# When the second chunk of NF4 lines waits for the next step's normalisations, weight rounding moves between exponentials, and a prologue runs on VectorE alone

## The chip, the cores and the metric

One core of one Trainium2 chip runs the whole program. The metric is the device time of one execution in microseconds. Lower is better.

## The reference

Two sequences of 1024 tokens, model width 512, float32. A grouped-query attention with a sliding window of 64 and a gated MLP whose weights are NF4-coded:

```python
x = x + attn(layernorm(x))      # 32 query heads, 8 key/value heads, head size 128
x = x + ffn(layernorm(x))       # silu(x Wg) * (x Wu), then Wd; inner width 1792

# attn: s = q k^T / sqrt(128), masked to j <= i and i - j < 64; p = softmax(s); o = p v; o wo^T
# ffn:  W = NF4_CODE[codes] * absmax per block of 64, for Wg, Wu (1792 x 512) and Wd (512 x 1792)
```

## The kernel before

Every product is made of three: each float32 matrix is split into a rounded part ("hi", float32r) and the rest ("lo"), and TensorE adds hi x hi, hi x lo and lo x hi. ScalarE or GpSimd makes a hi by a copy, and VectorE or GpSimd makes the lo by a subtraction.

The attention runs in 32 steps of 512 tokens. Two steps, one even and one odd, make an iteration: the two halves of a sequence for one key/value head and its four query heads. There are 16 iterations, 8 for each sequence. Each step works on four tiles j = 0 to 3:

- TensorE: scores 0 to 3 (L1281), with the last two output products of the step before between them; then the projections of the *next* step, in the order values, keys, query 0 to 3 (`project`: L1202 and L1203 use the rounded weights qkv_hi, and L1207, four matmuls at the end of each, uses qkv_lo); values(j), the product of probabilities and v (`ps_o`), is placed behind query 1, 2, 3 and behind outputs 0; outputs(k) multiplies with wo (`ps_r<-wo_hi`).
- VectorE: mask and maximum (`softmax`), reciprocal of the row sum (L918), transposes of blocks (`turn`, L931), pT_lo (the lo part of the transposed probabilities, L840), oT_lo, the residual sum (L997), and the second half of the NF4 decoding of the previous step's two chunks (`nf_least` L846 to L849, `nf_halves` L856 and L857, `nf_scaled` L863 and L867).
- ScalarE: the exponentials (`exps`, L661), the rounded parts (L565), copies of q and k.
- GpSimd: the normalisation of the probabilities (`normalise`, L484, four a step), the lo parts of the weights (`split_qkv` L439 with six pieces in an odd step, `split_wo` L447 with four in an even step), and the first half of the decoding, `nf_lines`: eight straight lines over a chunk of 128 x 256 codes, ten TENSOR_SCALAR instructions (L461 to L477). A step has two chunks.
- SyncE: all big transfers, in one order written by hand: codes, the transposed probabilities through DRAM and back, scales, the next weights (`w_raw`), and the decoded chunks out.

Each engine has its own list of instructions, in the order in which the code of its block is written, and semaphores alone order them across engines. Projection piece 0 is values, 1 keys, 2 to 5 the queries; L1202 waits for `qkv_rounded` of its piece and L1207 for `qkv_split`, only in an odd step, when the next step is an even one and has new weights. outputs(0) of an even step waits for all four `wo_split`. nf_least of the second chunk waits on VectorE for `nf_lines_done`. In the last step GpSimd has no chunk and no qkv, and splits the first FFN weights instead (`first_wf`).

The prologue loads x in tiles, normalises four of them (VectorE tiles 0 and 2, GpSimd 1 and 3), transposes them on TensorE into `ps_s` banks, two at a time, and starts the first projection when the fourth xnT_lo is there. TensorE repeats a transpose of the identity, 48 times at first and 10 times after each tile, to stay warm.

## Time and profile before

| | |
|---|---|
| median of 3 runs | 1620.76 us (1620.61 to 1621.88) |
| profiled execution | 1616.16 us, of which the span is 1614.3 us |
| mean granted TensorE clock | 0.996 of full |
| TensorE matmul busy | 1571.5 us (97%) |
| VectorE / ScalarE / GpSimd busy | 1104.5 / 652.7 / 816.8 us |

Busy times add up instructions that run on one engine; a matmul is pipelined, so a busy TensorE is not one at its peak. Times in rows count from the start of the span. A row of waits names the waiting engine and group and the work that ended the wait. An instruction's line is that of kernel.py before the change.

### The profile page before, as it was taken

Reading aid. Unit: us, or ns where it says so; the run is one execution under the profiler, and the core shown is the slowest. Engines: PE = TensorE matmul, PEld = TensorE weight load, DVE = VectorE, ACT = ScalarE, POOL = GpSimd, SP = SyncE. Lnnn points to the kernel's source line nnn. Section 1 sums busy time; section 2 is a strip of 40 time slices with the busy share of each in tenths; the row PEclk is TensorE's granted clock in tenths of the full one; section 3 lists DMA queues with packets and bytes.
Section 4 is the critical chain, followed back from the end, with each engine's and each line's share of the span. In section 5 each row is a group of like instructions: output and inputs, shape, how many; then the busy total and the mean of one; then the engine's idle time right before and its main releaser. Section 6 shows DMA issues by size and latency. Waiting matters only on the chain.

```text
span 1614.3 us, 26676 instructions
## 1 busy us (share of the span) xinstructions
PE 1571.5 (97%) x7864; PEld 1329.5 (82%) x7864; DVE 1104.5 (68%) x1992; ACT 652.7 (40%) x1815; POOL 816.8 (51%) x1234
## 2 busy tenths in 40 slices
PE   9998999999999999999999999997999999999999
PEld 8877888888888888888888888886778888888887
DVE  5677767777777878767777777777646685774333
ACT  3554545555454554545555455543411120110110
POOL 4646555564655546455665556654016575573200
PEclk9999999999999999999999999998999999999999
DMA  5444454444454444445444454444102121121002
GB/s 202 149 138 151 145 171 150 144 153 150 151 177 134 143 137 153 138 149 184 127 154 156 148 171 142 153 143 128 59 1 72 37 88 60 38 81 42 0 0 104
DMA packets 182162, 194.67 MB, mean 121 GB/s; under 512 B 20192, under 2 KB 147168, under 8 KB 178016
## 3 DMA queue, kind: packets, MB, share of 16 engines
q1 hardware_dynamic: 172896, 178.33, 33.6%
q10 hardware_dynamic: 9216, 15.73, 3.9%
q8 instruction: 23, 0.38, 0.1%
q14 instruction: 27, 0.22, 0.0%
HBM read 121.11 MB, written 57.15 MB: 110 GB/s over the span
## 4 chain that ended last, share of the span: by engine, by line
PE 35%; issue 20%; POOL 18%; SPq 10%; DMA 8%; DVE 8%; ACT 1%; POOLq 0%; ACTq 0%; DVEq 0%
PE ps_r L1157 11%; PE ps_o L1157 10%; PE ps_s L1157 9%; POOL probs L484 8%; SPq L289 7%; DMA w_ffn_dram<-nf_line 5%; POOL nf_line L468 4%; POOL qkv_lo L439 4%; DMA turn_dram<-turned 3%; SPq L251 1%; DVE pT_lo L840 1%; DVE turned L931 1%; PE ps_r L1202 1%; PE ps_r L1203 1%; PE ps_r L1207 1%
## 5 line engine op out<-in xcount | busy, mean ns | idle before, releaser
L1202 PE MATMUL ps_r<-xnT_hi,qkv_hi 128*128 128x512 f32 x768 | 303.1, 395 | 0.3 <-DVE xnT_lo L820 0.3
L1203 PE MATMUL ps_r<-xnT_lo,qkv_hi 128*128 128x512 f32 x768 | 299.2, 390 | 0.0
L661 ACT ACTIVATE probs<-probs,negmax 128x128 f32<-128x128 f32 x512 | 199.0, 392 | 126.6 <-DVE negmax L910 126.6
L484 POOL TENSOR_TENSOR probs<-probs,rsum 128x512 f32<-128x512 f32 x128 | 133.5, 1043 | 181.1 <-DVE rsum L918 179.1
L1207 PE MATMUL ps_r<-xnT_hi,qkv_lo 128*128 128x512 f32 x768 | 205.4, 389 | 0.0
L1157 PE MATMUL ps_r<-wo_hi,oT_hi 128*128 128x512 f32 x512 | 205.1, 401 | 0.0
L468 POOL TENSOR_SCALAR nf_line<-nf_line 128x256 f32<-128x256 f32 x420 | 191.4, 456 | 26.2
L1157 PE MATMUL ps_r<-wo_lo,oT_hi 128*128 128x512 f32 x512 | 199.6, 390 | 0.0
L1157 PE MATMUL ps_r<-wo_hi,oT_lo 128*128 128x512 f32 x512 | 199.5, 390 | 0.0
L763 ACT ACTIVATE silu_g<-ps_s 128x512 f32<-128x512 f32 x56 | 33.5, 599 | 341.2 <-PE ps_s L1157 341.2
L461 POOL TENSOR_SCALAR nf_line<-nf_q 128x256 f32<-128x256 int32 x84 | 35.9, 428 | 266.4 <-issue 190.0
L1207 PEld LDWEIGHTS ps_r<-xnT_hi,qkv_lo 128*128 128x128 f32 x768 | 144.1, 188 | 30.1
L931 DVE STREAM_TRANSPOSE turned<-probs 128x512 f32<-128x512 f32 x128 | 90.3, 706 | 113.5 <-POOL probs L484 113.3
L1202 PEld LDWEIGHTS ps_r<-xnT_hi,qkv_hi 128*128 128x128 f32 x768 | 144.3, 188 | 27.3 <-DVE xnT_lo L820 0.6
L1203 PEld LDWEIGHTS ps_r<-xnT_lo,qkv_hi 128*128 128x128 f32 x768 | 144.3, 188 | 26.5
L565 ACT ACTIVATE pT_hi<-pT_lo 128x512 fp32r<-128x512 f32 x128 | 80.8, 631 | 159.7 <-DMA pT_lo<-turn_dram 159.4
L840 DVE TENSOR_TENSOR pT_lo<-pT_lo,pT_hi 128x512 fp32r<-128x512 f32 x128 | 121.5, 950 | 30.2 <-ACT pT_hi L565 29.2
L1281 PEld LDWEIGHTS ps_s<-kT,qT 128*128 128x128 f32 x1024 | 128.7, 191 | 8.9 <-ACT qT L606 1.1
L493 POOL TENSOR_SCALAR qkv_hi<-w_raw 128x512 fp32r<-128x512 f32 x42 | 28.8, 685 | 211.0 <-PE ps_r L1157 132.4
L1281 PE MATMUL ps_s<-kT,qT 128*128 128x128 f32 x1024 | 129.8, 275 | 0.8 <-ACT qT L606 0.7
L439 POOL TENSOR_TENSOR qkv_lo<-w_raw,qkv_hi 128x512 fp32r<-128x512 f32 x96 | 122.3, 1295 | 0.5
L1100 DVE TENSOR_TENSOR resid<-ps_o,resid 128x512 f32<-128x512 f32 x112 | 77.4, 691 | 65.8 <-PE ps_o L1157 65.2
(94 smaller groups left out, 3535.4 us busy)
## 6 DMA issues: line engine op xcount, KB each, us to landing
turn_dram<-turned SPq DMA_DIRECT2D x160, 256.0 KB, 2.0
pT_lo<-turn_dram SPq DMA_DIRECT2D x512, 64.0 KB, 2.0
w_raw<-w_qkv_dram SPq DMA_DIRECT2D x15, 1536.0 KB, 6.7
w_raw<-w_o_dram SPq DMA_DIRECT2D x16, 1024.0 KB, 5.3
vshift<-vtile ACTq DMA_DIRECT2D x48, 256.0 KB, 3.6
nf_q<-codes_dram SPq DMA_DIRECT2D x84, 128.0 KB, 2.5
nf_am<-absmax_dram SPq DMA_DIRECT2D x168, 64.0 KB, 2.7
w_ffn_dram<-nf_line SPq DMA_DIRECT2D x84, 128.0 KB, 1.8
```

The lines of the kernel that those rows point to most:

```text
L289: sp.dma_start(land[32 * k:32 * k + 32].rearrange("p (b x) -> p b x", b=4), source[k]).then_inc(sem(done), 16)
L439: pool.tensor_tensor(qkv_lo[:, cols], w_raw[:, cols], qkv_hi[:, cols].bitcast(F32), ALU.subtract).then_inc(sem("qkv_split"), 1)
L468: last = pool.tensor_scalar(L[j], {0: q, 7: L[3], 8: L[7]}[shift], slope, intercept, ALU.mult, ALU.add)
L484: pool.tensor_tensor(p, p, rsum[:, j, :, None].broadcast_to([P, 4, P]), ALU.mult).then_inc(sem("normalised"), 1)
L661: last = act.activation(probs[:, j, t, :], probs[:, j, t, :], ACT.Exp, bias=negmax[:, j % 2, t:t + 1], accum_out=rowsum[:, j, t:t + 1])
L840: return dve.tensor_tensor(lo, ps, hi.bitcast(F32), ALU.subtract)
L931: dve.transpose(turned_out(j % 2), probs[:, j].rearrange("p t k -> p (t k)")).then_inc(sem("p_turned"), 1)
L1157: last = pe.matmul(ps, s, m, start=(a == 0), stop=(a == n - 1))
L1202: pe.matmul(ps, part(qkv_hi, k), xnT_hi[:, k, toks], start=(k == 0), stop=False)
L1203: pe.matmul(ps, part(qkv_hi, k), xnT_lo[:, k, toks], start=False, stop=False)
L1207: last = pe.matmul(ps, part(qkv_lo, k), xnT_hi[:, k, toks], start=False, stop=(k == KC - 1))
L1281: last = pe.matmul(ps_s[j % 2][:, at:at + P], qT[:, g, 2 * j + b].rearrange("p h q -> p (h q)"), kT[:, u, keys], start=True, stop=True)
```

## The change

Five things move. On GpSimd, `nf_lines` of an even step's second chunk moves from before the odd step's normalisations to behind them and before the last two of `split_qkv`; that of an odd step moves behind the next even step's normalisations and before `split_wo`; pieces 0 to 3 of `split_qkv` stand together behind normalisation 1; and the last step's `first_wf` stands behind all four normalisations. On ScalarE, `round_qkv` of pieces 0 to 3 moves from the end of the even step to between the second and third group of exponentials of the odd one. On SyncE, the load of the second chunk's codes moves behind the load of the weights. In the prologue, VectorE makes all four first normalisations, tiles 2 and 3 are transposed into the banks of `ps_o`, the warm-up shrinks, and the first values projection gets an order of its own that leaves the products with xnT_lo to the end. The move of `nf_scaled` behind `point("query0")` changes the order only where extra work hangs on that point.

```diff
-WARM_UP = 48
-WARM_BETWEEN = 10
+WARM_UP = 18
+WARM_BETWEEN = 3
...
+        def first_banks(t):
+            return ps_o if t in (2, 3) else ps_s
...
                 if nf:
                     load_codes(i, c, 0)
-                    load_codes(i, c, 1)
...
                 if load is not None:
                     load()
+                if nf:
+                    load_codes(i, c, 1)
                 if nf_before:
                     nf_store(i, c, -1)
...
                 c = 2 * it
                 for j in range(4):
                     normalise(i, c, j)
+                if i is not None or it:
+                    nf_lines(i, c - 1, 1)
                 split_wo(i, it)
                 if nf:
                     nf_lines(i, c, 0)
-                    nf_lines(i, c, 1)
                 normalise(i, c + 1, 0)
-                if nf:
-                    split_qkv(i, it + 1, 0, 1)
                 normalise(i, c + 1, 1)
                 if nf:
-                    split_qkv(i, it + 1, 1, 4)
-                else:
-                    first_wf(0, 2)
+                    split_qkv(i, it + 1, 0, 4)
                 normalise(i, c + 1, 2)
-                if not nf:
-                    first_wf(2, 4)
                 normalise(i, c + 1, 3)
                 if nf:
+                    nf_lines(i, c, 1)
                     split_qkv(i, it + 1, 4, 6)
                     nf_lines(i, c + 1, 0)
-                    nf_lines(i, c + 1, 1)
-
-            first_normalise(1)
-            first_normalise(3)
+                else:
+                    first_wf(0, 4)
...
-                for j in range(4):
-                    exps(j)
+                exps(0)
+                exps(1)
+                if not even and ahead:
+                    round_qkv(i, c // 2 + 1, 0, 4)
+                exps(2)
+                exps(3)
...
-                    if even and (i is not None or c + 2 < STEPS):
-                        round_qkv(i, c // 2 + 1, 0, 4)
...
                 pT(1)
+                point("query0")
                 chunk(0, nf_scaled)
-                point("query0")
...
             normalise1(0)
             rstds(1, 2, 2)
+            normalise1(1)
...
             normalise1(2)
             rstds(3, 4, 4)
+            normalise1(3)
...
+            def first_values():
+                pe.wait_ge(sem("qkv_split"), 1)
+                pe.wait_ge(sem("xnT_rounded"), 4)
+                ps = ps_r[v_bank(0)][:]
+                w = [slice(k * HD, k * HD + HD) for k in range(KC)]
+                for k in range(KC):
+                    pe.matmul(ps, qkv_hi[:, w[k]], xnT_hi[:, k, 0:STEP], start=(k == 0), stop=False)
+                    pe.matmul(ps, qkv_lo[:, w[k]], xnT_hi[:, k, 0:STEP], start=False, stop=False)
+                pe.wait_ge(sem("xnT_split"), 4)
+                for k in range(KC):
+                    last = pe.matmul(ps, qkv_hi[:, w[k]], xnT_lo[:, k, 0:STEP], start=False, stop=(k == KC - 1))
+                last.then_inc(sem("proj_ready"), 1)
...
-            values_of(None, 0)
+            first_values()
```

GpSimd's list before the change, from the second chunk of the first even step to the odd step's last weight subtraction (L461 to L477 are a chunk's lines, L484 a normalisation, L439 the lo part of a piece of qkv):

```order
L461 TENSOR_SCALAR nf_line<-nf_q 128x256
L462 TENSOR_SCALAR nf_line<-nf_q 128x256
L468 TENSOR_SCALAR nf_line<-nf_q 128x256
L468 TENSOR_SCALAR nf_line<-nf_line 128x256 x5
L477 TENSOR_SCALAR nf_line<-nf_line 128x256 x2
L484 TENSOR_TENSOR probs<-probs,rsum 128x512
L439 TENSOR_TENSOR qkv_lo<-w_raw,qkv_hi 128x512
L484 TENSOR_TENSOR probs<-probs,rsum 128x512
L439 TENSOR_TENSOR qkv_lo<-w_raw,qkv_hi 128x512 x3
L484 TENSOR_TENSOR probs<-probs,rsum 128x512 x2
L439 TENSOR_TENSOR qkv_lo<-w_raw,qkv_hi 128x512 x2
```

The same place in GpSimd's list of the changed kernel, whose line numbers are a little lower (L482 is the normalisation, L437 the lo part, L459 to L475 the lines):

```order
L482 TENSOR_TENSOR probs<-probs,rsum 128x512 x2
L437 TENSOR_TENSOR qkv_lo<-w_raw,qkv_hi 128x512 x4
L482 TENSOR_TENSOR probs<-probs,rsum 128x512 x2
L459 TENSOR_SCALAR nf_line<-nf_q 128x256
L460 TENSOR_SCALAR nf_line<-nf_q 128x256
L466 TENSOR_SCALAR nf_line<-nf_q 128x256
L466 TENSOR_SCALAR nf_line<-nf_line 128x256 x5
L475 TENSOR_SCALAR nf_line<-nf_line 128x256 x2
L437 TENSOR_TENSOR qkv_lo<-w_raw,qkv_hi 128x512 x2
```

The chunk's ten instructions have moved from ahead of the four normalisations to between the last of them and the last two subtractions.

GpSimd's list of the changed kernel in the loop, from an even step's fourth normalisation to the first of the four subtractions of wo (L445; ISA and REGISTER_ALU only set registers):

```order
L482 TENSOR_TENSOR probs<-probs,rsum 128x512
L451 ISA
L454 REGISTER_ALU
L459 TENSOR_SCALAR nf_line<-nf_q 128x256
L460 TENSOR_SCALAR nf_line<-nf_q 128x256
L461 REGISTER_ALU
L466 TENSOR_SCALAR nf_line<-nf_q 128x256
L466 TENSOR_SCALAR nf_line<-nf_line 128x256 x5
L470 ISA
L475 TENSOR_SCALAR nf_line<-nf_line 128x256 x2
L444 REGISTER_ALU
L445 TENSOR_TENSOR wo_lo<-w_raw,wo_hi 128x512
```

Before the change the normalisation and the first subtraction of wo stood next to each other; a chunk's lines have moved in between.

ScalarE's list around the first odd step's exponentials before the change:

```order
L565 ACTIVATE qkv_hi<-w_raw 128x512 x4
L661 ACTIVATE probs,rowsum<-probs,negmax 128x128 x16
L565 ACTIVATE qkv_hi<-w_raw 128x512 x2
L565 ACTIVATE kT<-ps_r 128x64
L565 ACTIVATE kT<-ps_r 128x512
```

And in the changed kernel, where L559 is the copy and L655 the exponential:

```order
L655 ACTIVATE probs,rowsum<-probs,negmax 128x128 x8
L559 ACTIVATE qkv_hi<-w_raw 128x512 x4
L655 ACTIVATE probs,rowsum<-probs,negmax 128x128 x8
L559 ACTIVATE qkv_hi<-w_raw 128x512 x2
L559 ACTIVATE kT<-ps_r 128x64
L559 ACTIVATE kT<-ps_r 128x512
```

The four roundings have moved from ahead of all sixteen exponentials to the middle of them.

## Rows read from the trace of the kernel before

**Rows 1.** The page, engines: busy us (share of the span) x instructions.

```profile
PE 1571.5 (97%) x7864; PEld 1329.5 (82%) x7864; DVE 1104.5 (68%) x1992; ACT 652.7 (40%) x1815; POOL 816.8 (51%) x1234
```

**Rows 2.** The waits of TensorE, whole run: total us, times, longest.

```profile
PE ps_o L1157 <- DVE pT_lo L840: 17.9, 20, 2.9
PE ps_s L1172 <- DVE xn L814: 16.3, 5, 9.9
```

**Rows 3.** The timeline of GpSimd, an odd step: start us, duration us, group [idle before].

```profile
413.13 0.41 POOL L461 TENSOR_SCALAR nf_line<-nf_q 128x256 f32<-128x256 int32 x1 [3.80 <-issue]
...
417.17 0.88 POOL L477 TENSOR_SCALAR nf_line<-nf_line 128x256 f32<-128x256 f32 x2 [0.19 <-POOL nf_line L468]
...
428.48 1.04 POOL L484 TENSOR_TENSOR probs<-probs,rsum 128x512 f32<-128x512 f32 x1 [2.31 <-DVE rsum L918]
429.48 2.54 POOL L439 TENSOR_TENSOR qkv_lo<-w_raw,qkv_hi 128x512 fp32r<-128x512 f32 x2
```

**Rows 4.** The timeline of VectorE, the same odd step.

```profile
416.69 0.18 DVE L918 RECIPROCAL rsum<-rowsum 128x4 f32<-128x4 f32 x1 [0.82 <-ACT probs L661]
...
418.99 0.17 DVE L918 RECIPROCAL rsum<-rowsum 128x4 f32<-128x4 f32 x1
...
430.88 1.69 DVE L840 TENSOR_TENSOR pT_lo<-pT_lo,pT_hi 128x512 fp32r<-128x512 f32 x1
```

**Rows 5.** The timeline of TensorE, the same odd step.

```profile
431.08 1.07 PE L1207 MATMUL ps_r<-xnT_hi,qkv_lo 128*128 128x512 f32 x4
432.82 0.36 PE L1157 MATMUL ps_o<-pT_hi,vshift 128*128 128x256 f32 x1 [0.67 <-DVE pT_lo L840]
...
435.44 1.07 PE L1207 MATMUL ps_r<-xnT_hi,qkv_lo 128*128 128x512 f32 x4
436.35 0.28 PE L1157 MATMUL ps_o<-pT_hi,vshift 128*128 128x256 f32 x1
```

**Rows 6.** The timeline of GpSimd, the even step behind it.

```profile
462.14 5.67 POOL L447 TENSOR_TENSOR wo_lo<-w_raw,wo_hi 128x512 fp32r<-128x512 f32 x4
471.89 0.41 POOL L461 TENSOR_SCALAR nf_line<-nf_q 128x256 f32<-128x256 int32 x1 [4.08 <-DMA w_ffn_dram<-nf_line]
...
476.67 0.88 POOL L477 TENSOR_SCALAR nf_line<-nf_line 128x256 f32<-128x256 f32 x2 [0.19 <-POOL nf_line L468]
```

**Rows 7.** The timeline of VectorE, the same even step.

```profile
465.15 1.51 DVE L856 TENSOR_TENSOR nf_line<-nf_line 128x256 f32<-128x256 f32 x1
466.58 1.51 DVE L857 TENSOR_TENSOR nf_line<-nf_line 128x256 f32<-128x256 f32 x1
...
469.40 0.68 DVE L840 TENSOR_TENSOR oT_lo<-ps_o,oT_hi 128x512 fp32r<-128x512 f32 x1
```

**Rows 8.** VectorE groups, whole run: ns of one, min/median/max.

```profile
L840 DVE TENSOR_TENSOR pT_lo<-pT_lo,pT_hi x128: 677/690/1795, 50.2 to 1136.1; 128x512 fp32r<-128x512 f32 x128
...
L848 DVE SCALAR_TENSOR_TENSOR nf_line<-nf_line x84: 415/419/617, 82.2 to 1453.6; 128x256 f32<-128x256 f32 x84
```

**Rows 9.** The timeline of TensorE, two even steps.

```profile
123.23 0.36 PE L1157 MATMUL ps_o<-pT_hi,vshift 128*128 128x256 f32 x1 [1.32 <-DVE pT_lo L840]
...
473.48 0.28 PE L1157 MATMUL ps_o<-pT_hi,vshift 128*128 128x256 f32 x1
...
474.19 0.40 PE L1157 MATMUL ps_r<-wo_hi,oT_hi 128*128 128x512 f32 x1
```

**Rows 10.** The timeline of ScalarE, the even step.

```profile
467.59 0.60 ACT L565 ACTIVATE oT_hi<-ps_o 128x512 fp32r<-128x512 f32 x1 [0.19 <-PE ps_o L1157]
```

**Rows 11.** The prologue: timelines of GpSimd and TensorE, and a transfer.

```profile
11.58 2.08 POOL L422 TENSOR_SCALAR xn<-resid,meanvar,rstd 128x512 f32<-128x512 f32 x1 [3.44 <-DVE rstd L807]
...
15.79 0.50 PE L1202 MATMUL ps_r<-xnT_hi,qkv_hi 128*128 128x512 f32 x1 [0.32 <-DVE xnT_lo L820]
...
w_raw<-w_qkv_dram SPq DMA_DIRECT2D x1, 512.0 KB, 6.3
```

**Rows 12.** The last step: timelines of TensorE and VectorE.

```profile
1126.15 1.12 PE L1172 MATMUL ps_s<-ident,xn 128*128 128x128 f32 x4 [9.89 <-DVE xn L814]
...
1123.33 0.71 DVE L931 STREAM_TRANSPOSE turned<-probs 128x512 f32<-128x512 f32 x1 [4.10 <-POOL probs L484]
```

More of the change, by code:

```diff
@@ L416, in waits_end @@
                 pool.sem_inc(sem("pool_waits"), 1)
-            def first_normalise(t):
-                pool.wait_ge(sem("rstd_ready"), t + 1)
-                if t >= 2:
-                    pool.wait_ge(sem("xnT_ready"), t - 1)
-                pool.tensor_scalar(xn[:, t % 2, :], resid[:, t, :], meanvar[:, t, 0:1], rstd[:, t:t + 1],
-                                   ALU.subtract, ALU.mult).then_inc(sem("first_xn_ready"), 1)
             def split_qkv(i, it, at, to):
@@ L580, in norm1_hi @@
             def norm1_hi(t):
-                norm_hi(t, xnT_hi, ps_s, t % SEQ_TILES)
+                norm_hi(t, xnT_hi, first_banks(t), t % SEQ_TILES)
             def norm2_hi(t):
@@ L828, in norm1_lo @@
             def norm1_lo(t):
-                norm_lo(t, xnT_lo, xnT_hi, ps_s, t % SEQ_TILES)
+                norm_lo(t, xnT_lo, xnT_hi, first_banks(t), t % SEQ_TILES)
             def normalise2(t):
@@ L1161, in transposes @@
             def transposes(n, ps):
-                if n in (1, 3):
-                    pe.wait_ge(sem("first_xn_ready"), (n + 1) // 2)
-                else:
-                    pe.wait_ge(sem("xn_ready"), n // 2 + 1 if n < 4 else n - 1)
-                if n >= 2:
-                    pe.wait_ge(sem("xnT_split"), n - 1)
+                pe.wait_ge(sem("xn_ready"), n + 1)
+                if n >= 4:
+                    pe.wait_ge(sem("xnT_split"), n - 1 if n >= 6 else n - 3)
                 for k in range(KC):
@@ L1178, in tile1 @@
                     pe.wait_ge(sem("masked"), 4 * (2 * N_KV - 2 + (t - SEQ_TILES) // 4) + 3 + t % 2)
-                transposes(t, ps_s)
+                transposes(t, first_banks(t))
             def tile2(t):
```

## The prediction, made before the changed kernel ran

> **What bounds the kernel now.** The page's engine line first: TensorE is busy 97% of the span, GpSimd 51%, VectorE 68% [rows 1]. So time is won or lost only where TensorE stands still, and the view to read next is what it waits for [rows 2]: 17.9 us in 20 waits for pT_lo, the small half of the transposed probabilities, and 16.3 us in 5 waits for the normalised x. All other engines have slack. The question is what the new order does to the moments at which they hand over to TensorE. I read one odd step (scores near 413 to 420 us) and the even step behind it; the other loop iterations repeat them.
>
> In the odd step GpSimd is in a queue of its own making [rows 3]: the chunk's lines end at 418.05 and the first normalisation comes only then, though its reciprocal has been there since 416.87 [rows 4]; subtractions of the weights (L439, 1.27 us each, 2.54 for two) stand between the normalisations. The fourth normalisation ends at 429.52 and the last two subtractions run until 432.02. VectorE's pT_lo then takes 1.69 us where its median over the run is 0.69 [rows 4, 8], because GpSimd's TENSOR_TENSOR runs beside it, and TensorE starts the first product of values at 432.82. It could have started at 431.99: four L1207 matmuls take 0.91 us of issue (435.44 to 436.35), and the group ahead began at 431.08 [rows 5]. The printed wait of 0.67 is 0.16 short of that 0.83, as the end of a matmul is modelled.
>
> **The change, part by part.** All in terms of these two steps.
>
> *Odd step, what goes away.* With the chunk's lines gone from in front, normalisation 0 starts at about 416.9, normalisation 1 at 419.2 (its reciprocal ends at 419.16 [rows 4]). ScalarE rounds four weight pieces ahead of its exponentials now and between the second and third group of them then. I cost that at nothing: the third group's sums are wanted by a reciprocal that VectorE comes to only after the fourth softmax, and if that cover were gone, each piece would cost the 0.6 us of such a copy ([rows 10] has one of the same size). GpSimd then does four subtractions in a row, 419.2 + 1.04 + 4 x 1.27 = 425.3, so normalisation 2 is about where it is now, and normalisation 3 starts at 428.6 (428.48 now) and ends at 429.7. pT_lo starts at 431.0 and, as only TENSOR_SCALAR of 0.41 us run beside it, takes about 0.75: TensorE finds it ready at 432.0. The wait for values 0 is gone.
>
> *Odd step, what comes.* Behind normalisation 3 GpSimd now has the ten instructions of the second chunk's lines ahead of the last two subtractions. The ten take 4.92 us when VectorE does nothing from SBUF (413.13 to 418.05 [rows 3]) and 5.66 us beside VectorE's work (471.89 to 477.55 [rows 6]); in the new place pT_lo 0 and 1 and four NF4 operations run beside them, so I take 5.7. They end at 429.75 + 5.7 = 435.45, and the subtraction of piece 4 at 436.8. Query 2 needs that piece: its last four matmuls (L1207) began at 435.44, 2.62 us behind values 0 [rows 5], so they would be due at 431.99 + 2.62 = 434.6 and start at about 437.0. **A wait of 2.4 us takes the place of 0.83.** Bounds: 1.5 us (lines in 4.92 us) to 2.7 us (VectorE takes the port first). Piece 5, due 3.4 us later, is in time. VectorE's next NF4 group, which wants the lines from 435.2, collides with the two subtractions and makes pT_lo 2 some 2 us late, but it hides in the same wait.
>
> *Even step.* Now the four subtractions of wo (L447) follow the normalisations at once, 462.14 to 467.81, and VectorE pays three times, for pT_lo 0 as in the odd step and with 1.51 us for each of two NF4 operations [rows 6, 7]. TensorE has slack there. With the lines of the odd step's second chunk in front, L447 runs from 462.25 + 5.7 = 467.95 to about 473.5. VectorE's oT_lo 0 hangs on ScalarE's copy, done at 468.19 [rows 10], and ends at 468.9; its next four NF4 operations take 0.42 us each now [rows 8]. Beside L447 each waits for the GpSimd instruction that is under way, and the rows of 465.15 and 466.58 show the beat: one per 1.43 us. So 469.5, 471.0, 472.4, 473.8, then pT_lo 2 at 474.4 and values 2 at 474.7, where TensorE comes for it at 473.48 [rows 9]. **A new wait of 1.2 us**; wo's last piece, done at 473.5, is due at 474.19 and 1.2 later with the wait. Bounds: 0 (if two of the four do not collide, next sentence) to 1.6.
>
> Two of the four are SCALAR_TENSOR_TENSOR, and no row shows one beside a GpSimd TENSOR_TENSOR. What the trace shows is the longest of L848, 617 ns against a median of 419 [rows 8], so something holds it up too, and a TENSOR_TENSOR with one input in PSUM that keeps its 0.68 us [rows 7]. So I let all four collide. If the two were exempt, the wait would be 0 and the sum 20 us less. The Trainium skill (SBUF — State Buffer, section Who interferes with whom) says that a VectorE instruction with two SBUF inputs contends with a GpSimd instruction that reads SBUF, whatever its name; by that rule all four collide and the wait is the 1.2 us, which the 1.51 us of the TENSOR_TENSOR rows agree with.
>
> *SyncE's queue.* The second codes load moves behind the weights' load. It waits for lines that are done (435.5 and 468.0) before the queue comes there (about 441 and 474), and its data is wanted 20 us later: nothing. The weights' load itself waits for the last wo subtraction, 473.5, just in time.
>
> *VectorE-only prologue.* TensorE's first projection starts at 15.79, when the fourth xnT_lo is done [rows 11]. GpSimd's second normalisation starts at 11.58 and takes 2.08 us, and GpSimd's weight split stands behind it. A VectorE operation over 512 columns takes 0.7 us at most [rows 7], so with all four there tile 1 is ready at 6.7, tiles 2 and 3 by 9.7 and four xnT_lo by 12.4; the weights land 6.3 us after their issue [rows 11], so the first split is done by 11. The first values product needs only the rounded half and starts at 11.0: 4.8 us earlier, and the steps behind hang on TensorE and VectorE, which both shift. I take 4.3, as the shorter warm-up leaves gaps of about 1 us, and the granted clock might come later; that is not to be read from this trace. Bounds 2.5 and 4.8.
>
> *Last step.* Normalisation 2 and 3 no longer stand behind the FFN's first splits. The wait of 9.89 us [rows 12] hangs on turn 3 at 1123.33, which waits for normalisation 3. Without the splits of two pieces in each gap turn 3 could come about 3.7 us earlier (two pairs of a rounding and a subtraction, 0.6 and 1.3 us by the sizes of [rows 3, 10]); but the splits then run beside xn and pT_lo and cost VectorE some 1.7. I take 2 us, bounds 1 and 4.
>
> *Sum.* Of the 17.9 us, the four waits outside odd steps (steps 0, 2, 18, 31; that of step 2, 1.32 us, stands in [rows 9]) are about 4.9, so 13.0 us in 16 waits go, and 16 x 0.16 of modelled tail: -15.6. Odd steps: 15 x 2.4 = +36.0. Even steps: 15 x 1.2 = +18.0, and steps 2 and 18, whose chain is already 1.3 us late and now reaches values 2 with that, +2. Some of the other waits for xn, 16.3 less 9.9 us [rows 2], lie in steps 14 and 15 and overlap the new ones: -3. Prologue -4.3, last step -2. Together +31.1 us. The profiled execution took 1616.2 us (1.9 around its span); the median of the three runs shown is 1620.8, 4.6 above it, and I add the sum to the median: **1652 us**.
>
> **Rivals.**
> 1. *Only the odd wait comes.* The even step's operations slip between the subtractions or the two SCALAR_TENSOR_TENSOR do not collide: 31.1 - 20 = +11, 1632 us.
> 2. *Only the even wait comes.* Piece 4 in time would need the lines done by 433.3, in 3.6 us, under every row of theirs: -15.6 + 20 - 1.5 - 6.3, about 1617 us.
> 3. *Faster: GpSimd's normalisations stop being late and the rest has room.* The waits go and none comes: 1620.8 - 15.6 - 6.3, 1599 us. For it: GpSimd is idle 2.31 us before normalisation 3 and 4.08 us before the lines of an even step [rows 3, 6]. It decides if normalisation 3 ends 2.4 us earlier than I have it (427.3), that is, if normalisation 2 did not stand behind four subtractions. The new order keeps it behind all four, against it.
> 4. *Knock-on.* VectorE gets the port first each time and wo's last piece passes 475.4, the weights' load behind it slips too: 1668 us.
>
> **How the numbers follow.** Chances: both waits 0.62, only odd 0.14, only even 0.04, neither 0.10, knock-on 0.10. The likeliest gives 1652, its own range by the bounds (odd 1.5 to 2.7, even 0.6 to 1.6) 1630 to 1664. The range for 8 in 10 leaves out rivals 2 and 3 and the worst of 4: 1622 to 1670. A measurement tells 0.2% (3.2 us) from no change; faster: rival 3 and part of 2, 0.13; same 0.04; slower 0.83.
>
> **What would show it.** In the changed profile: TensorE's waits for pT_lo in odd steps gone; a new wait of L1207's counterpart on qkv_lo, some 15 of about 2.4 us; waits for pT_lo at values 2 of even steps, about 1.2 us; GpSimd's last two subtractions of an odd step 5.7 us behind its fourth normalisation; the first projection near 11 us. I am wrong if TensorE's idle time on qkv_lo is under 10 us in total, or if pT_lo 2 ends before values 1 does.

## The result, and the profile after

| | before | changed |
|---|---|---|
| median of the runs on one chip | 1620.68 us (1617.89 to 1621.88, 4 runs) | 1656.49 us (1655.87 to 1658.22, 4 runs) |
| profiled execution, its span | 1616.16 us, 1614.3 us | 1658.22 us, 1656.6 us |
| mean granted clock | 0.996 | 0.990 |

The ratio is 1.0225, with a 95% interval of 1.0212 to 1.0238: slower by 36 us. The two profiled executions are 42.1 us apart, so the sums below, which are made from traces, have that to explain.

The engine line of the page first, which answers to [rows 1].

```profile
PE 1583.3 (96%) x7806; PEld 1329.6 (80%) x7806; DVE 1167.9 (70%) x1994; ACT 655.0 (40%) x1815; POOL 853.4 (52%) x1232
```

VectorE and GpSimd are busy 63 and 37 us longer, with nearly the same number of instructions. That is a first sign that instructions on these two stretch each other. What TensorE waits for (total, times, longest), beside [rows 2]:

```profile
PE ps_r L1200 <- POOL qkv_lo L437: 32.7, 14, 2.5
PE ps_o L1154 <- DVE pT_lo L836: 22.7, 17, 2.5
PE ps_s L1165 <- DVE xn L810: 8.4, 6, 6.0
```

The first row is new. The second has the name of a row of before and another content: of its 17 waits 14 are at values 2 of even steps, where the kernel before has none. Its waits in steps 2 and 18, of 1.32 us ([rows 9]) and 1.38 us, stood at values 0 and are gone. An odd step, GpSimd's timeline (beside [rows 3]):

```profile
441.21 1.04 POOL L482 TENSOR_TENSOR probs<-probs,rsum 128x512 f32<-128x512 f32 x1 [2.31 <-DVE rsum L914]
442.33 0.41 POOL L459 TENSOR_SCALAR nf_line<-nf_q 128x256 f32<-128x256 int32 x1
...
443.88 3.15 POOL L466 TENSOR_SCALAR nf_line<-nf_line 128x256 f32<-128x256 f32 x5
447.22 0.87 POOL L475 TENSOR_SCALAR nf_line<-nf_line 128x256 f32<-128x256 f32 x2 [0.19 <-POOL nf_line L466]
448.17 2.93 POOL L437 TENSOR_TENSOR qkv_lo<-w_raw,qkv_hi 128x512 fp32r<-128x512 f32 x2
```

and TensorE's in the same step (beside [rows 5]):

```profile
444.62 0.34 PE L1154 MATMUL ps_o<-pT_hi,vshift 128*128 128x256 f32 x1
...
447.01 0.39 PE L1196 MATMUL ps_r<-xnT_lo,qkv_hi 128*128 128x512 f32 x1
449.72 1.19 PE L1200 MATMUL ps_r<-xnT_hi,qkv_lo 128*128 128x512 f32 x4 [2.32 <-POOL qkv_lo L437]
```

Read them together. The fourth normalisation ends at 442.25, the chunk's lines take from 442.33 to 448.09, and the first of the two subtractions ends at 449.67. TensorE's four matmuls with that piece begin at 449.72. They were due 0.23 us behind 447.01, so the real wait is 2.48 us, of which the row prints 2.32. Values 0, at 444.62, waits for nothing any more. The even step behind it, GpSimd, VectorE and TensorE (beside [rows 6, 7, 9]):

```profile
475.60 1.04 POOL L482 TENSOR_TENSOR probs<-probs,rsum 128x512 f32<-128x512 f32 x1 [2.32 <-DVE rsum L914]
...
482.57 5.60 POOL L445 TENSOR_TENSOR wo_lo<-w_raw,wo_hi 128x512 fp32r<-128x512 f32 x4
```

```profile
482.68 0.69 DVE L836 TENSOR_TENSOR oT_lo<-ps_o,oT_hi 128x512 fp32r<-128x512 f32 x1 [0.99 <-ACT oT_hi L559]
483.29 0.86 DVE L842 SCALAR_TENSOR_TENSOR nf_line<-nf_line 128x256 f32<-128x256 f32 x1
484.07 1.51 DVE L843 TENSOR_TENSOR nf_line<-nf_line 128x256 f32<-128x256 f32 x1
485.50 1.52 DVE L844 SCALAR_TENSOR_TENSOR nf_line<-nf_line 128x256 f32<-128x256 f32 x1
486.95 1.51 DVE L845 TENSOR_TENSOR nf_line<-nf_line 128x256 f32<-128x256 f32 x1
488.38 0.88 DVE L836 TENSOR_TENSOR pT_lo<-pT_lo,pT_hi 128x512 fp32r<-128x512 f32 x1
```

```profile
489.31 0.39 PE L1154 MATMUL ps_o<-pT_hi,vshift 128*128 128x256 f32 x1 [1.21 <-DVE pT_lo L836]
```

The four subtractions of wo stand from 482.57 to 488.17, and VectorE's four NF4 operations, which took 0.38 to 0.42 us each ([rows 8] has one), take 0.86, 1.51, 1.52 and 1.51. Then pT_lo 2 is late and values 2 waits 1.21 us.

One thing was not expected at all. The next view gives stretches of TensorE: from and to, length, busy time and instructions, granted clock, DMA share, GB/s.

```profile
87.50:90.70 3.20, 3.20 (x12) 0.50 0.49 144
162.60:165.90 3.30, 3.30 (x12) 0.51 0.40 117
667.70:671.00 3.30, 3.30 (x11) 0.50 0.34 101
708.70:712.00 3.30, 3.30 (x11) 0.50 0.86 286
742.80:746.10 3.30, 3.30 (x12) 0.50 0.47 142
```

Five times the granted clock was at the lower of its two levels (0.50, 1.2 GHz) for 3.4 us, each time from the end of a wait of 2.2 to 2.5 us to 1.3 us behind it; four of the waits are for qkv_lo and one, at 708.62, is for pT_lo. The trace of before has no such short fall outside the last step.

### The profile page after: what moved, and what is told of

Read it like the earlier page. It is cut to its first block, busy times and chain, and to the rows that moved or that the text cites. A ratio compares the mean times of both kernels' runs of the same rounds, so it can differ in the third digit from the quotient of the medians.

```text
span 1656.6 us, 26600 instructions
## 1 busy us (share of the span) xinstructions
PE 1583.3 (96%) x7806; PEld 1329.6 (80%) x7806; DVE 1167.9 (70%) x1994; ACT 655.0 (40%) x1815; POOL 853.4 (52%) x1232
## 3 DMA queue, kind: packets, MB, share of 16 engines
q1 hardware_dynamic: 172896, 178.33, 32.7%
## 4 chain that ended last, share of the span: by engine, by line
PE 33%; issue 28%; POOL 24%; SPq 6%; DMA 5%; DVE 3%; ACT 1%; POOLq 0%; ACTq 0%; DVEq 0%
PE ps_r L1154 11%; PE ps_o L1154 10%; PE ps_s L1154 9%; POOL probs L482 7%; POOL qkv_lo L437 6%; POOL nf_line L466 5%; SPq L293 5%; DMA turn_dram<-turned 4%; POOL wo_lo L445 4%; DVE turned L927 1%; POOL nf_line L459 1%; POOL nf_line L460 1%; POOL nf_line L475 1%; SPq L273 1%; PE ps_r L1200 1%
## 5 line engine op out<-in xcount | busy, mean ns | idle before, releaser
L482 POOL TENSOR_TENSOR probs<-probs,rsum 128x512 f32<-128x512 f32 x128 | 133.1, 1040 | 432.4 <-DVE rsum L914 432.4
L655 ACT ACTIVATE probs<-probs,negmax 128x128 f32<-128x128 f32 x512 | 198.7, 390 | 158.1 <-DVE negmax L906 158.0
L1200 PE MATMUL ps_r<-xnT_hi,qkv_lo 128*128 128x512 f32 x764 | 207.2, 393 | 32.7 <-POOL qkv_lo L437 32.7
L466 POOL TENSOR_SCALAR nf_line<-nf_line 128x256 f32<-128x256 f32 x420 | 218.5, 520 | 26.3
L559 ACT ACTIVATE pT_hi<-pT_lo 128x512 fp32r<-128x512 f32 x128 | 80.7, 630 | 148.6 <-DMA pT_lo<-turn_dram 148.6
L993 DVE TENSOR_TENSOR resid<-ps_r,resid 128x512 f32<-128x512 f32 x128 | 87.9, 687 | 67.8 <-PE ps_r L1154 66.3
L437 POOL TENSOR_TENSOR qkv_lo<-w_raw,qkv_hi 128x512 fp32r<-128x512 f32 x96 | 126.7, 1346 | 1.7
L559 ACT ACTIVATE oT_hi<-ps_o 128x512 fp32r<-128x512 f32 x128 | 76.6, 598 | 117.3 <-PE ps_o L1154 112.6
```

What stands on the lines that cost most here:

```text
L437: pool.tensor_tensor(qkv_lo[:, cols], w_raw[:, cols], qkv_hi[:, cols].bitcast(F32), ALU.subtract).then_inc(sem("qkv_split"), 1)
L466: last = pool.tensor_scalar(L[j], {0: q, 7: L[3], 8: L[7]}[shift], slope, intercept, ALU.mult, ALU.add)
L482: pool.tensor_tensor(p, p, rsum[:, j, :, None].broadcast_to([P, 4, P]), ALU.mult).then_inc(sem("normalised"), 1)
L559: return act.activation(out_, in_, ACT.Copy)
L655: last = act.activation(probs[:, j, t, :], probs[:, j, t, :], ACT.Exp, bias=negmax[:, j % 2, t:t + 1], accum_out=rowsum[:, j, t:t + 1])
L993: dve.tensor_tensor(r, ps_r[o_bank(c, k)][:], r, ALU.add).then_inc(sem("out_added"), 1)
```

## The experiments

Times are medians, with the ratio to the kernel before and its 95% interval; the kernel before was run beside each set (1619.61, 1620.49 and 1620.42 us).

### What makes piece 4 late

**Qkv first.** Only in the odd step, the two subtractions go ahead of the chunk's lines.

```diff
                 if nf:
-                    nf_lines(i, c, 1)
                     split_qkv(i, it + 1, 4, 6)
+                    nf_lines(i, c, 1)
                     nf_lines(i, c + 1, 0)
```

> The changed kernel with GpSimd's last two weight subtractions of an odd step ahead of the even step's second chunk of lines, nothing else. Theory (the wait on qkv_lo is only the chunk's ten instructions in front of piece 4): TensorE's 14 waits of 2.3 us on qkv_lo vanish; pT_lo 0 meets the subtractions again and costs 0.6 to 0.9 us in odd steps; the lines are now late for VectorE's next NF4 group, 0 to 0.5 us at values 2; the even steps' waits of 1.2 us stay. Together 1635 us (1628 to 1642). Rival (the subtractions are late because VectorE's operations hold them up at the port, wherever they stand): under 5 us better than the changed kernel, 1652 or more.

Measured: 1643.56 us, ratio 1.0152 (1.0137 to 1.0167), expected 1635. The waits of TensorE:

```profile
PE ps_o L1154 <- DVE pT_lo L836: 39.5, 44, 2.8
PE ps_s L1165 <- DVE xn L810: 9.3, 6, 6.0
```

No wait for qkv_lo is left: it did come from the lines in front. But three waits for pT_lo stand in each iteration now: 1.20 us at values 2 of the even step, and 0.77 and 0.40 us at values 0 and 2 of the odd one. The subtractions run beside pT_lo 0 again, as before the change. The expectation had the last of the three at 0 to 0.5 us; it came at the upper end of that, and both of the new waits cost their unprinted 0.16 us besides.

### What makes the even step's pT_lo 2 late

**NF4 operations later.** VectorE's `nf_least` of the second chunk goes behind pT_lo 2 and oT_lo 1.

```diff
                 point("query1")
-                chunk(1, nf_least)
                 pT(2)
                 oT(1)
+                chunk(1, nf_least)
                 point("query2")
```

> The changed kernel with VectorE's first NF4 operations of the second chunk behind pT_lo 2 and oT_lo 1 instead of ahead of them. Theory (four of them are held up beside GpSimd's wo subtractions, and pT_lo 2 stands behind them): the even steps' waits of 1.2 us for pT_lo at values 2 vanish, at most 0.3 us comes at values 3; the odd steps' waits on qkv_lo stay or shrink by 0.2 us; 1638 us (1632 to 1644). Rival (pT_lo 2 is late by its own collision and by the chain ahead of it): the waits move to values 3 or stay, 1652 or more.

Measured: 1664.38 us, ratio 1.0284 (1.0268 to 1.03). My expectation of 1638 missed, and the rival held. Waits:

```profile
PE ps_r L1200 <- POOL qkv_lo L437: 34.0, 14, 2.6
PE ps_o L1154 <- DVE pT_lo L836: 17.7, 22, 1.3
PE ps_s L1165 <- DVE xn L810: 9.1, 6, 6.0
PE ps_r L1154 <- POOL wo_lo L445: 3.2, 2, 1.7
```

At 496.56 values 3 waits 1.17 us, where values 2 had waited 1.21. VectorE in front of it:

```profile
490.58 0.41 DVE L842 SCALAR_TENSOR_TENSOR nf_line<-nf_line 128x256 f32<-128x256 f32 x1
490.91 1.51 DVE L843 TENSOR_TENSOR nf_line<-nf_line 128x256 f32<-128x256 f32 x1
...
495.62 0.88 DVE L836 TENSOR_TENSOR pT_lo<-pT_lo,pT_hi 128x512 fp32r<-128x512 f32 x1
```

Moving the four operations out of one pT_lo's way puts them, with four more, into the way of the next. The clock also had eight short falls in this run (mean 0.987).

**Both.** The two edits above together.

> Both edits of the two kernels before this one. Theory (the two waits are independent and add up): 1608 to 1618 us, with pT_lo 0 of odd steps the one wait left, 0.6 to 0.9 us each, so no slower than the kernel before the change. Rival (removing one wait uncovers others behind it): 1625 or more.

Measured: 1628.64 us, ratio 1.0058 (1.0043 to 1.0074). The rival held here too: waits for pT_lo of 28.7 us in 30, steadily 1.17 at values 3 of even steps and 0.77 at values 0 of odd ones. Compared with the two alone it is the fastest of the three, and it has no short fall of the clock.

### One part undone

**Even part undone.** The odd step's second lines return to the end of their step; wo's subtractions follow the normalisations directly.

```diff
                 for j in range(4):
                     normalise(i, c, j)
-                if i is not None or it:
-                    nf_lines(i, c - 1, 1)
                 split_wo(i, it)
...
                     nf_lines(i, c + 1, 0)
+                    nf_lines(i, c + 1, 1)
```

> The changed kernel with one part undone: the second chunk's lines of an odd step stand again at the end of their own step, so the subtractions of wo follow the normalisations of the even step directly; those of the even step stay behind the odd step's normalisations. Theory (each placing of the lines has a wait of its own): the waits of TensorE for pT_lo at values 2 of even steps (1.2 us each, 2.4 in steps 2 and 18) vanish, the 14 waits for qkv_lo of 2.5 us stay as they are. 22.7 us less than the changed kernel's 1656: 1634 us, range 1628 to 1642. Rival (the even wait comes from VectorE being late through the whole iteration, whichever part makes it late): the waits for pT_lo stay and the time is 1650 us or more.

Measured: 1650.14 us, ratio 1.0185 (1.017 to 1.0199), where 1634 was expected. The waits are what the theory said:

```profile
PE ps_r L1199 <- POOL qkv_lo L437: 33.1, 14, 2.5
PE ps_s L1164 <- DVE xn L809: 10.1, 7, 6.0
PE ps_o L1153 <- DVE pT_lo L835: 3.6, 6, 1.3
```

19 us of waiting for pT_lo are gone and only 6 us of time. The missing part is in the clock, whose mean is 0.983 in the profiled execution and 0.980 to 0.981 in the three others (0.990 to 0.992 with the changed kernel). TensorE around the wait of one odd step:

```profile
441.94 0.40 PE L1194 MATMUL ps_r<-xnT_hi,qkv_hi 128*128 128x512 f32 x1
...
444.89 1.47 PE L1199 MATMUL ps_r<-xnT_hi,qkv_lo 128*128 128x512 f32 x4 [2.32 <-POOL qkv_lo L437]
...
447.44 0.63 PE L1194 MATMUL ps_r<-xnT_hi,qkv_hi 128*128 128x512 f32 x1
447.87 0.63 PE L1195 MATMUL ps_r<-xnT_lo,qkv_hi 128*128 128x512 f32 x1
```

Starts of matmuls are 0.43 us apart at 447.44, where they are 0.23 apart elsewhere. And the stretches, columns as above:

```profile
302.40:305.70 3.30, 3.30 (x12) 0.50 0.45 137
374.00:377.40 3.40, 3.40 (x12) 0.51 0.42 128
445.70:449.00 3.30, 3.30 (x12) 0.50 0.44 134
517.40:520.70 3.30, 3.30 (x12) 0.50 0.43 131
```

The same fall comes eleven times in the span, at most once an iteration, each time behind a wait for qkv_lo; three of the 14 such waits have none behind them. Whether it really is the wait is tried below.

**Odd part undone.** The even step's second lines return ahead of the odd step's normalisations.

```diff
                     nf_lines(i, c, 0)
+                    nf_lines(i, c, 1)
                 normalise(i, c + 1, 0)
...
                 normalise(i, c + 1, 3)
                 if nf:
-                    nf_lines(i, c, 1)
                     split_qkv(i, it + 1, 4, 6)
```

> The changed kernel with the other part undone: the second chunk's lines of an even step stand again ahead of the odd step's normalisations, and the last two subtractions of qkv follow the fourth normalisation directly; those of the odd step stay behind the next even step's normalisations. Theory: the 14 waits for qkv_lo (32.7 us) vanish, a wait of about 0.8 us for pT_lo at values 0 of odd steps returns in 15 steps (+12), the 1.2 us at values 2 of even steps stay: 1656 - 33 + 12 = 1635 us, range 1628 to 1642; with the undoing of the even part the two effects should add to about the changed kernel's loss. Rival (the lines ahead of the normalisations now delay the four subtractions in a row and piece 3 or 4 is late instead): waits for qkv_lo stay over 10 us in sum and the time is over 1645 us.

Measured: 1632.28 us, ratio 1.0072 (1.0057 to 1.0087), expected 1635. Waits for qkv_lo are gone, and the pT_lo row holds both kinds:

```profile
PE ps_o L1154 <- DVE pT_lo L836: 34.9, 31, 2.8
```

with 1.22 us at values 2 of the even step (478.49) and 0.78 at values 0 of the odd one (436.46). Undoing the even part saved 6.4 us and undoing the odd part 24.2, together 30.6 of the 35.8 us by which the changed kernel is slower than the one before. No run undoes both, and the clock has 11 short falls in the one, 2 in the other and 5 in the changed kernel, so the two do not simply add up.

### Does standing still let the clock fall?

**Filled wait.** The kernel with the even part undone, and eight more matmuls that do nothing ahead of the piece that waits.

```diff
+                if piece == 4 and c % 2 == 0 and (i is not None or c >= 2):
+                    for _ in range(8):
+                        pe.matmul(ps, part(qkv_hi, 0), xnT_hi[:, 0, toks], start=True, stop=True)
                 for k in range(KC):
```

> The run with the even part undone (1650.1 us), and TensorE repeats eight times the first matmul of the projection piece whose last four matmuls wait 2.5 us for qkv_lo, in every even step's piece 4 (8 x 0.23 = 1.8 us of added work, which is thrown away as the next matmul starts the bank anew). In the profile of that run the granted clock was at its lower level for 3.4 us eleven times, each once per iteration and 0.5 to 8 us behind that wait. Theory (standing still for 2.5 us is what makes the clock fall, and that ate what the vanished pT_lo waits gave): with the wait cut to about 0.7 us the clock does not fall in the loops and 11 x 1.7 = 19 us come back, although TensorE has more to do: 1631 us, range 1628 to 1640. Rival (the clock falls for the engines' whole activity, or the time was lost otherwise): it falls as often and the time stays at 1648 to 1652 us, or more by added work.

Measured: 1633.44 us, ratio 1.0074 (1.0056 to 1.0092). With more work the kernel is 16.7 us faster than without. Against the run with the even part undone, TensorE from 222 to 1130 us (ten of the eleven falls lie there; columns: length, busy, clock, DMA share, GB/s), first the kernel with the filled wait, then the one without:

```profile
222.00:1130.00 908.00, 899.43 (x4665) 1.00 0.46 148
```

```profile
222.00:1130.00 908.00, 877.15 (x4481) 0.98 0.46 145
```

None of the eleven falls is left in the loops. The wait itself, 33.1 us before, is 7.3 us, since the added matmuls stand in it. So without the long wait no fall came, and a fall cost about 1.5 us: with each iteration where one is gone TensorE is 1.5 us further ahead of the kernel without the filling. The Trainium skill (TensorE: Matmul & The Clock Gate, HAM oscillation — how this bites in real kernels) tells of a kernel whose repeated waits let the clock fall once per repetition. The eleven falls at 0.50 here are of that kind, though not every repetition has one, and the waits ahead of them, 2.3 to 2.5 us, are shorter than the 3 to 5 us of that kernel.

**Filled wait in the changed kernel.** The same eight matmuls in the changed kernel.

> The changed kernel (1656.5 us) with the same eight repeated matmuls ahead of the projection piece that waits for qkv_lo, 1.8 us of added work in a wait of 2.5. Theory: of its five short falls of the clock those behind the qkv_lo wait go, up to 5 x 1.7 = 8.5 us: 1649 us, range 1646 to 1655; the wait for qkv_lo falls from 2.3 to 0.5 us each and the one at values 2 of even steps stays 1.2. Rival: no difference, 1656 us, or slower by the added work.

Measured: 1656.78 us, ratio 1.0223 (1.0207 to 1.024); the changed kernel has 1.0225. The expected 7 us did not come. Two short falls remain instead of five; the four behind a wait for qkv_lo are gone, and each gave back 1.2 to 1.6 us. But one that wasn't there came at 127.7 us, and in step 15, where no wait for qkv_lo stood, the eight matmuls cost their whole 1.9 us. What remains of the gain, 1.3 us between the profiled executions, is too small for the interval.

**Filled waits in the last step.** On top of the kernel "with room" below, transposes of the identity ahead of the transposes that wait for xn.

```diff
-                "keys": [(tile2, 0), (tile2, 1)], "query0": [(tile2, 2)], "query1": [(tile2, 3)],
-                "query2": [(tile2, 4), (tile2, 5)], "query3": [(tile2, 6), (tile2, 7)]})
+                "keys": [(tile2, 0), (tile2, 1)], "query0": [(warm, 45), (tile2, 2)],
+                "query1": [(warm, 4), (tile2, 3)],
+                "query2": [(warm, 5), (tile2, 4), (warm, 5), (tile2, 5)],
+                "query3": [(warm, 5), (tile2, 6), (warm, 3), (tile2, 7)]})
```

> The run with room (1610.6 us), and in the last attention step TensorE repeats transposes of the identity (45, then 4, 5, 5, 5 and 3) ahead of the transposes of the second normalisation that it waits for (6.0 us for the first, then 0.6 to 0.8 each), as the prologue does. Theory (the two falls of the clock in the last step, 17 us in sum, come from these waits, and its matmuls then take 0.21 us each where 0.12 is usual): the clock stays up there and 3 to 6 us come back: 1606 us, range 1603 to 1609. Rival (VectorE and GpSimd set the time of that step, TensorE's clock is hidden): 1609 to 1612 us.

Measured: 1610.57 us, ratio 0.9943 (0.9927 to 0.9959), against 0.994 without the filling: no difference in the medians, the rival. The clock did stay up. First the kernel with the filling, then without (columns: length; PE, PEld, DVE, ACT, POOL busy; clock; DMA):

```profile
1105.00:1140.00 35.00, 29.25 (x192) 25.51 (x191) 28.20 (x47) 15.77 (x39) 16.43 (x16) 1.00 0.38 121
```

```profile
1105.00:1140.00 35.00, 24.58 (x118) 20.63 (x117) 27.56 (x44) 14.94 (x40) 16.80 (x16) 0.76 0.38 121
```

In that stretch VectorE is busy 28 of 35 us, and TensorE's longer matmuls lie mostly in its waits. The two traces do differ: from values 3 of step 30 to values 3 of step 31 it is 35.46 us with the filling (1096.40 to 1131.86) and 37.68 without (1097.02 to 1134.70). These 2.2 us are less than the medians can tell, whose intervals reach about 2.6 us to either side. The 17 us at the lower clock thus cost some 2 us in the last step, where five times 3.4 us cost 7.5 in the loops of the changed kernel.

### The prologue alone, and a version with room

**Prologue only.** The kernel before with the new prologue and nothing else.

```diff
+            normalise1(1)
...
+            normalise1(3)
...
-            first_normalise(1)
-            first_normalise(3)
...
-            values_of(None, 0)
+            first_values()
```

> The kernel before with the new prologue alone. Theory: the first projection starts at 11.1 us instead of 15.8, and 1.2 us are given back at values 0 of step 0, so 3.4 us less, 1617.3 us (ratio 0.998). Rival (the gain of the prologue is given back in the first iteration, whose chains hang on loads): no difference.

Measured: 1613.71 us, ratio 0.9965 (0.9951 to 0.9979). The first projection starts at 11.34, values 0 of step 0 at 47.11 where the trace of before has 51.58. Its profiled execution took 1615.81 us, which is no gain over the 1616.16 of before: three short falls of the clock and steady waits that differ by tenths gave the 4.5 us back in that one execution. The medians, six runs against eleven, do show the gain.

**Room.** From the prologue-only kernel, all lines stay where they were before the change; the subtractions of qkv stand as four between normalisations 1 and 2, one between 2 and 3, and one behind; the chunk's store goes ahead of the weights' load; `first_wf` and `round_qkv` stand as in the change.

```diff
                 normalise(i, c + 1, 1)
-                    split_qkv(i, it + 1, 1, 4)
+                    split_qkv(i, it + 1, 0, 4)
                 normalise(i, c + 1, 2)
+                    split_qkv(i, it + 1, 4, 5)
                 normalise(i, c + 1, 3)
-                    split_qkv(i, it + 1, 4, 6)
+                    split_qkv(i, it + 1, 5, 6)
```

> The kernel before with the new prologue and the four roundings between the exponentials, and on GpSimd only two things moved: both chunks' lines of the odd step's place stay ahead of its normalisations, but the subtractions stand as four between normalisations 1 and 2, one between 2 and 3, one behind 3, so that at most one subtraction runs beside pT_lo 0; the store of the decoded chunk goes ahead of the weights' load. Theory (VectorE loses 1.1 us for each TENSOR_TENSOR of GpSimd that runs beside one of its own with two inputs from SBUF, and it is the number of those in front of the first pT_lo of a step that decides): the wait at values 0 of odd steps falls from 0.8 to 0.4 or less, no other wait comes, 1603 us, range 1598 to 1610. Rival (normalisation 0, made late by the lines, moves all that follows, and the fifth subtraction makes normalisation 3 late): the wait is 0.8 or more, 1614 us or more.

Measured: 1610.59 us, ratio 0.994 (0.9925 to 0.9955), the fastest of all kernels here with the one above, and faster than before and after. It missed its 1603. The waits:

```profile
PE ps_o L1154 <- DVE pT_lo L835: 11.8, 21, 1.6
```

The iteration is no shorter than before (68.3 us). Values 0 of the odd step is late by 0.29 us instead of some 0.8, but values 3 has a wait of 0.26 (436.83), as turn 3 stands nearer to values 0 than it did. What it gains over the prologue alone is 3 us, with intervals that just overlap, and 4.7 us between the two spans. In the traces that lies mostly in steps 1, 3 and 19: the kernel with the prologue alone waits there 1.82, 1.82 and 2.20 us for pT_lo at values 0 (82.97, 155.74, 714.54), and the clock falls behind the first and the third of them. Here the first is 0.58 us (82.32) and the other two are gone.

**Reciprocal first.** As before, with VectorE's fourth reciprocal ahead of the four NF4 operations.

```diff
-                chunk(0, nf_least)
                 recip(3)
+                chunk(0, nf_least)
                 turn(3)
```

> As the run before it, and VectorE makes the fourth reciprocal ahead of the first four NF4 operations instead of behind them, so that GpSimd's fourth normalisation and the subtraction behind it start about 1 us earlier and end before pT_lo 0 begins. Theory: the waits for pT_lo in steady odd steps vanish; 1597 us, range 1592 to 1605. Rival (the fourth normalisation waits for GpSimd's subtraction, not for the reciprocal): no difference from the run before it.

Measured: 1630.35 us, ratio 1.0063 (1.005 to 1.0076), 20 us slower than with the two lines the other way round, where I expected 6 faster and my rival no difference: both wrong. VectorE in an even step:

```profile
461.77 0.13 DVE L913 RECIPROCAL rsum<-rowsum 128x4 f32<-128x4 f32 x1
461.83 0.39 DVE L841 SCALAR_TENSOR_TENSOR nf_line<-nf_line 128x256 f32<-128x256 f32 x1
462.13 1.27 DVE L842 TENSOR_TENSOR nf_line<-nf_line 128x256 f32<-128x256 f32 x1
463.32 1.51 DVE L843 SCALAR_TENSOR_TENSOR nf_line<-nf_line 128x256 f32<-128x256 f32 x1
464.76 1.50 DVE L844 TENSOR_TENSOR nf_line<-nf_line 128x256 f32<-128x256 f32 x1
466.19 0.70 DVE L926 STREAM_TRANSPOSE turned<-probs 128x512 f32<-128x512 f32 x1
```

The earlier reciprocal sets GpSimd's normalisation 3 and the subtractions off at once, and they run beside the four operations, which took 0.41 us each in the kernel without the edit (one from its odd step):

```profile
421.75 0.41 DVE L843 SCALAR_TENSOR_TENSOR nf_line<-nf_line 128x256 f32<-128x256 f32 x1
```

The three that collide lose 3 us, and turn 3 and pT_lo 0 come late. TensorE has slack for that in most even steps. It pays in the odd ones, where two of the four collide (1.26 us at 429.43, 1.50 us at 430.61) and values 0 comes 0.66 us later than without the edit, some 7.5 of the 18.8 us between the two spans. Another 9.5 us lie in steps 1, 2 and 14 to 18, one fall of the clock of 6.8 us among them, and the rest is small waits at values 3.

## Why the prediction was right, term by term

The mechanism was as forecast: the wait for values 0 of odd steps goes, and a wait for the last subtractions and one at values 2 of even steps come. The runs with one part undone bear it out, as each takes away its own wait. Against the 42.1 us between the two traces (a printed wait of this kind lacks 0.16 us of the real one, as the prediction says of [rows 5]):

| term | predicted | in the trace |
|---|---|---|
| waits that go | -15.6 | -15.2 (one of 0.24 printed is left, in step 17) |
| odd steps, qkv_lo | +36.0 | +34.9 (32.7 printed, 14 waits) |
| even steps, with 2 and 18 | +20.0 | +20.9 (18.7 printed, 14 waits; 2.39 and 2.37 us in steps 2 and 18) |
| waits at values 0 of steps 2 and 18 | 0 | -3.0 (1.32 and 1.38 printed, both gone) |
| overlap in steps 14 and 15 | -3 | -3.0 (values 0 of step 14 is 18.1 us behind its time of before, that of step 16 15.1) |
| prologue | -4.3 | -3.4 |
| last step | -2 | -0.8 |
| short falls of the clock | none | +7.5 (5 of about 1.5) |
| sum | +31.1 | +37.9 |

4.2 us of the 42.1 are in none of the terms. Most of them stand right behind the new waits, where TensorE needs some 0.15 us more than the wait itself: from values 2 to values 3 of step 12 it takes 3.59 us (489.31 to 492.90) where the kernel before takes 3.44 (473.48 to 476.92), and from values 0 to values 1 of step 11 it takes 6.13 us (444.62 to 450.75) for 3.53 (432.82 to 436.35), 2.60 more, of which the wait is 2.48. There are 28 such waits.

Against the median the forecast of 1652 is 4.5 us short. That it is no more is in part luck. The trace of before is of an execution 4.5 us faster than its median and that of the changed kernel of one 1.7 us slower, so the traces differ by 6.3 us more than the medians do. What the prediction lacked, the 7.5 us of the falls and the 4.2 us in no term, come to 11.7 us, and the two waits that it let stand, 3.0 us, work against them.

**The odd wait.** Its price held: lines in 5.76 us (5.7 predicted), the first subtraction in 1.50 us instead of the 1.27 I took, a wait of 2.48 instead of 2.4. The count was one too high. Step 15 has none: the transposes of the second sequence's tiles stand between its projections and give GpSimd time. The subtractions ahead of the lines (qkv first) and the odd part undone both take these waits away.

**The even wait.** The disputed term was whether the two SCALAR_TENSOR_TENSOR collide with GpSimd's TENSOR_TENSOR. They do: the second of them took 1.52 us against 0.42 alone. Three of the four went at the beat of 1.43 us that the prediction read from [rows 7], and the first took 0.86. The real wait is 1.37 us: oT_lo 0 was as forecast relative to the subtractions, and pT_lo 2 itself took 0.88 instead of 0.6, beside the next chunk's lines. The +2 us for steps 2 and 18 did not come: the wait of 1.3 us moved there from values 0 to values 2 and was in the time before already, so even steps cost 17.9 us net and not 20.0. One reading was wrong and did no harm: the oT_lo of [rows 7] starts at 469.40, when L447 has ended (467.81), so it does not show that an operation with an input in PSUM is spared. The changed kernel does: its oT_lo at 482.68 takes 0.69 us beside L445. The Trainium skill (SBUF — State Buffer, section Who interferes with whom) says that a VectorE instruction with two SBUF inputs contends with a GpSimd instruction that reads SBUF; the 1.51 and 1.52 us above agree. Rival 1 hung on their being exempt, and falls.

**The prologue** was sized right at its start (11.14 instead of 15.79, 4.65 us) and lost 1.2 us at the first values: the wait there is 2.50 us instead of 1.29, which I had not looked for. No part of the change explains it. The changed kernel with the filled wait has the same code up to there and waits 1.29. In both, GpSimd's four subtractions of wo run beside VectorE's first two pT_lo. In the changed kernel the two pT_lo take 3.08 us together (46.69) and the subtractions 5.43; in the other they take 0.67 and 0.84 us (46.72, 48.23) and the subtractions 5.92. So in the first kernel it is VectorE that gives way, in the second GpSimd. What decides which of the two does stays open.

**The last step** was the term with the worst size. The longest wait for xn fell from 9.89 to 5.99 us, as I reckoned (3.7), but less than 1 us reached the end. A clock at full speed there, tried on the kernel with room, gave 2.2 us in the trace and nothing in the medians; VectorE is busy for 28 us of the 35.

**The term that I did not have** is the clock outside the last step. The prediction named it for the prologue only. It is the largest part of what the traces differ by beyond the sum. With the even part undone six more falls took 9 us of a gain of 19 us of waits in the trace, and more in the other executions, whose clock was lower still.

**Rivals.** No odd or even wait alone (rivals 1 and 2), none without new waits (3). The knock-on (4) appears only in the runs with the NF4 operations later, where outputs 0 waits for wo_lo twice, 3.1 and 3.2 us in sum.

**What stays open.** The same wait of 2.3 us for qkv_lo was followed by a fall eleven times in one kernel, four times in the changed one, and in most of its iterations (449.72 for one) by none. The filled wait shows that the wait is needed for these falls, not why it isn't always enough; the trace of before waits 2.87, 2.09 and 2.08 us (160.06, 538.57, 576.46) with no fall behind them, and the kernel with the prologue alone has falls behind 1.82 and 2.07 us. The added matmuls also move all that follows in time, which no run separates from the shorter wait. No run undoes the move of ScalarE's roundings or of the codes' load alone. The kernel with room has the roundings moved and no wait for them.

## What to carry to other kernels

Before an instruction of one engine is moved, write down what the other engine that shares its way to SBUF will be doing at the new place: here a 0.4 us operation became 1.5 us, and a kernel with two lines of VectorE swapped is 20 us slower. Ask of each freed wait which instruction is the next to be due, and price the queue in front of that one. And where TensorE is the bound, a wait of about 2 us may cost more than itself. Cheap work in it gave 16.7 us in one kernel and nothing that the medians show in another, and it is a loss in those passes of the loop that don't really wait.

## What the runs showed of the hardware that was not expected

- Waits of 1.8 to 2.8 us of TensorE (the shortest with the prologue alone at 82.97, the longest with qkv first at 699.93) can be followed by 3.4 us at the lower clock, at a cost of about 1.5 us each. With eight added matmuls of 0.23 us in the wait none of eleven falls was left, and the kernel with more work was 16.7 us faster.
- A VectorE operation of 128x256 with both inputs in SBUF takes up to 1.5 us beside GpSimd's TENSOR_TENSOR and 0.61 beside its TENSOR_SCALAR (the changed kernel at 478.67), 0.42 alone. GpSimd pays as well: five TENSOR_SCALAR took 3.15 us beside such work of VectorE and 2.29 where VectorE had none (the kernel before at 414.69). Which of the two engines gives way can differ between kernels with the same code up to that point, as in step 0 above.
